# TensorE turns the identity in the waits of each stage's front, and the last stage's weights are made ready during the scan

**Trace summary.** One profiled execution on the slowest core, in us unless ns is written; L12 is line 12 of the kernel. 1 busy time (PEld: TensorE's weight loads), 2 busy tenths in 40 slices (PEclk: granted clock), 3 DMA queues, 4 the chain that ended last, 5 costly groups with the idle time before them and its releaser, 6 DMA issues. The chain is left out here.

```text
span 3274.2 us, 88570 instructions
## 1 busy us (share of the span) xinstructions
PE 3023.0 (92%) x34175; PEld 2461.8 (75%) x34175; DVE 2199.9 (67%) x5201; ACT 2009.3 (61%) x3697; POOL 926.0 (28%) x800
## 2 busy tenths in 40 slices
PE   8999999959999999999977999999999997878699
PEld 6888888737877877877866887787787786544598
DVE  5777777756666666666634778778778776664643
ACT  5777777647767667767733666666666675332353
POOL 3444444336555555655620000000000000110110
PEclk9999999969999999999988999999999999889699
DMA  2112111148887888887973111111111110741200
GB/s 79 58 59 66 62 58 58 38 104 151 150 136 145 150 136 148 152 146 140 173 197 119 34 41 53 47 41 47 54 41 47 47 34 24 230 141 52 88 20 26
DMA packets 664877, 294.34 MB, mean 90 GB/s; under 512 B 550747, under 2 KB 639792, under 8 KB 664576
## 3 DMA queue, kind: packets, MB, share of 16 engines
q1 hardware_dynamic: 626176, 237.71, 34.1%
q10 hardware_dynamic: 38400, 52.44, 4.8%
HBM read 125.95 MB, written 29.88 MB: 48 GB/s over the span
## 5 line engine op out<-in xcount | busy, mean ns | idle before, releaser
L1096 POOL TENSOR_TENSOR wide_parts<-wide_prob,wide_parts 128x1024 f16<-128x1024 f32 x256 | 548.7, 2143 | 398.1 <-ACT wide_parts L1282 329.9
L1385 DVE TENSOR_REDUCE wide_row_max<-wide_score 128x1 f32<-128x1024 f32 x256 | 312.7, 1221 | 163.2 <-PE wide_score L1130 161.6
L1130 PE MATMUL wide_score<-wide_kT,wide_qT 128*128 128x512 f32 x1536 | 413.1, 404 | 7.1 <-ACT wide_prob L1270 5.5
L1270 ACT ACTIVATE wide_prob<-wide_score,wide_neg_max 128x1024 f32<-128x1024 f32 x256 | 285.2, 1114 | 163.7 <-DVE wide_neg_max L1388 158.2
L641 ACT ACTIVATE mask_prob<-mask_prob,mask_row_min 128x256 f32<-128x256 f32 x512 | 232.1, 503 | 161.6 <-DVE mask_row_min L730 161.6
L1130 PEld LDWEIGHTS wide_score<-wide_kT,wide_qT 128*128 128x128 f32 x1536 | 277.1, 189 | 67.9 <-issue 8.9
L1282 ACT ACTIVATE wide_parts<-wide_prob 128x1024 f16<-128x1024 f32 x256 | 269.9, 1054 | 18.5 <-ACT wide_prob L1270 9.2
L2217 DVE TENSOR_REDUCE cell_row_max<-cell_score 128x8 f32<-128x512 f32 x192 | 131.2, 684 | 171.6 <-PE cell_score L1853 169.8
L1146 PE MATMUL wide_turn<-wide_probT,wide_v 128*128 128x256 f16 x1536 | 189.6, 273 | 2.8 <-DMA wide_probT<-wide_parts 2.8
L1146 PE MATMUL wide_pv<-wide_probT,wide_v 128*128 128x256 f16 x1536 | 190.3, 274 | 1.2 <-DMA wide_probT<-wide_parts 1.2
L111 POOL TENSOR_TENSOR cell_var_eps<-cell_mean_var,const_eps 128x4 f32<-128x4 f32 x8 | 1.6, 200 | 670.5 <-DVE cell_mean_var L105 670.5
(11 more groups left out here) (338 smaller groups left out, 6878.3 us busy)
## 6 DMA issues: line engine op xcount, KB each, us to landing
cell_w_stage<-cell_weights ACTq DMA_DIRECT2D x24, 768.0 KB, 6.0
mask_ctx<-in_ctx SPq DMA_DIRECT2D x32, 512.0 KB, 3.9
ctx_ctx<-in_ctx SPq DMA_DIRECT2D x32, 512.0 KB, 4.4
mask_mask<-in_mask_BxS_ik SPq DMA_DIRECT2D x32, 256.0 KB, 4.0
wide_probT<-wide_parts SPq DMA_TRANSPOSE x512, 3.3
cell_w_stage<-in_L_ffn_We ACTq DMA_DIRECT2D x24, 256.0 KB, 2.7
cell_w_stage<-in_L_ffn_Wo ACTq DMA_DIRECT2D x24, 256.0 KB, 3.1
mask_x_ln<-in_x SPq DMA_DIRECT2D x32, 128.0 KB, 2.1
```

The costliest lines, as they stand in the source:

```text
L1096: pool.tensor_tensor(parts[:, s % 2, LO, :], prob[:, s % 2, :], parts[:, s % 2, HI, :], ALU.subtract).then_inc(part_lo, 1)
L1130: mm = pe.matmul(score[:, s % 2, half * 512:(half + 1) * 512], qT[:, u_par, a, s * P:(s + 1) * P], kT[:, par, b, half * 512:(half + 1) * 5 ...
L1270: act.activation(prob[:, s % 2, :], score[:, s % 2, :], ACT.Exp, bias=neg_max[:, s % 2:s % 2 + 1], scale=SHARP, accum_out=row_sum[:, u_par ...
L1385: dve.tensor_reduce(row_max[:, one], score[:, s % 2, :], AX.X, ALU.max).then_inc(max_found, 1)
```

**Old kernel.**

- measured time, median of 3: 3278.88 us (3271.15 to 3282.62)
- time of the profiled execution: 3276.0 us
- its span: 3274.2 us
- PE (TensorE matmul) busy: 3023.0 us, 92%
- DVE (VectorE) / ACT (ScalarE) busy: 2199.9 us, 67% / 2009.3 us, 61%
- POOL (GpSimd) busy: 926.0 us, 28%
- first loads of wide, ctx to scan, scan to ffn: about 670, 2914 and 3029 us
- mean granted TensorE clock (share of full): 0.963

**Computes.**

```
mask: attention on ctx_1024, 16 heads of 16, masked, biases on q, k, v, o
wide: attention of all 4096 rows on one context, 8 heads of 128, scores stretched by 1.5 about their mean
cell: 6 nodes, each q,k,v = ew[c]*(node @ We + be), 8-head attention, act_w*o + q; then a layernorm
ctx:  softmax(x ctx^T) ctx, per batch
scan: delta = sigmoid(x W_t^T + b_t)*0.99 + 0.01;  Bu = x W_b^T + b_b
      h_t = exp(A*delta_t) * h_{t-1} + Bu_t  (over the 64 steps of a batch)
      y = (h W_c^T + b_c + x*D) W_o^T + b_o
ffn:  Wq = W + stop_gradient(clip(round(W/s), -128, 127)*s - W), s = max|W|/127
      lin(x, W, b, A, B) = x Wq^T + b + 2 * (x A^T) B^T
      y = lin(gelu(lin(x, fc)), proj)   (256 -> 1024 -> 256)
```

**Patch.** There are four parts. `keep_clock` issues transposes of the identity into a PSUM bank that nothing reads at that time; it is called at the front of every stage, and between the early blocks of wide, cell and scan. The small maxima of wide and ffn go over partitions by two TensorE transposes and a VectorE reduction. Cell's second input is turned through the accumulator banks, early, and its projections lie around the first input's softmax. Scan and ffn share x in SBUF, and all of ffn's weight preparation is issued inside scan's steps; the low parts of the split weights are subtracted on GpSimd, where VectorE did it before.

```diff
+def keep_clock(pe, ident, bank, count):
+    for _ in range(count):
+        pe.transpose(bank[:, 0:P], ident[:, :], ident[:, :])
...
+class FfnWeights:                       # x_all and all of ffn's weights, in SBUF for both stages
...
+    def tensor_max_rows(self, pe, bank):
+        pe.wait_ge(self.max_found, 2)
+        pe.transpose(bank[0:2, 0:P], self.amax[:, :], self.ident[:, :]).then_inc(self.max_turned, 1)
...
+    def gpsimd_lo(self, pool, first, end):
+        for n in range(first, end):
+            out, _, _, split = self.products[n]
+            pool.wait_ge(self.w_hi, n + 1)
+            pool.tensor_tensor(split[self.LO], out, split[self.HI].bitcast(F32), ALU.subtract).then_inc(self.w_lo, 1)
...
 stage_masked_attention, tensor:
+        keep_clock(pe, ident, score[0], 24)
...
 stage_wide_attention, gpsimd:
-        for n in range(2):
-            rstd_of(n)
-        for m in range(2):
-            pool.wait_ge(top_found, m + 1)
-            pool.partition_all_reduce(all_top[:, m:m + 1], top[:, m:m + 1], P, RMAX).then_inc(top_shared, 1)
-        for n in range(2, NBLK - 1):
+        for n in range(NBLK):
             rstd_of(n)
...
 stage_wide_attention, tensor:
+        keep_clock(pe, ident, pv_ps, 24)
         pe.wait_ge(c_loaded, 16)
...
         for n in range(NBLK):
+            if n == 1:
+                pe.wait_ge(top_found, 2)
+                pe.transpose(misc_ps[0:2, 0:P], top[:, :], ident[:, :]).then_inc(top_turned, 1)
+                pe.wait_ge(top_spread, 2)
+                pe.transpose(misc_ps[:, P:P + 2], top_row[:, :], ident[0:2, 0:2]).then_inc(top_shared, 1)
...
+            if n + 2 < NBLK:
+                keep_clock(pe, ident, pv_ps, 8)
...
 stage_cell, tensor:
+        keep_clock(pe, ident, score[ROW - 1], 24)
         pe.wait_ge(w_loaded, 16 * W_LOADS)
...
-        for X in range(2):
-            scores_free(X)
-            turn_input(X, X)
...
-            project_v(0, X)
-            project_k(0, X)
-            project_q(X * DH, 0, 0, X)
-            scores(X * DH, (X + 1) * 6)
+        keep_clock(pe, ident, score[ROW - 1], 16)
+        turn_input(0, 0)
+        keep_clock(pe, ident, score[ROW - 1], 8)
+        pe.wait_ge(set_lo, 2)
+        pe.wait_ge(proj_copied, DH)
+        project_v(0, 0)
+        project_k(0, 0)
+        project_q(0, 0, 0, 0)
+        turn_input(1, 1, acc)
+        scores(0, 6)
+        pe.wait_ge(proj_copied, 6 + DH)
+        project_q(DH, 0, 0, 1)
+        scores_free(1, DH)
+        project_k(0, 1)
+        scores_free(1)
+        project_v(0, 1)
+        scores(DH, 2 * 6)
...
 stage_scan, tensor:
+        keep_clock(pe, ident, ffn_banks[0], 24)
         pe.wait_ge(w_loaded, 16 * LOADS)
...
             pe.wait_ge(state_done, n + 1)
+            if n == 7:
+                ffn.tensor_turn(pe, ffn_banks, ffn.fc_turns, len(ffn.turns))
...
+            if n == 3:
+                ffn.tensor_share_max(pe, ffn_banks[2])
             if follows(n, 2):
                 norm.tensor_turn(pe, n + 2, True)
                 project_in(n + 2, j, False)
+            if n == 2:
+                ffn.tensor_max_rows(pe, ffn_banks[2])
+            if n == 4:
+                pe.wait_ge(ffn.quant_step, 1)
+                ffn.tensor_turn(pe, ffn_banks, 0, ffn.small_turns)
+            if n == 5:
+                ffn.tensor_turn(pe, ffn_banks, ffn.small_turns, ffn.fc_turns)
+            if n == 6:
+                ffn.tensor_low_rank(pe, ffn_banks, 0, ffn.fc_loras)
         for n in range(2):
             norm.tensor_turn(pe, n, n > 0)
             project_in(n, n, n == 0)
+            keep_clock(pe, ident, ffn_banks[0], 6 if n == 0 else 24)
         steps(pe, step)
+        ffn.tensor_low_rank(pe, ffn_banks, ffn.fc_loras, ffn.loras)
...
 stage_scan, vector, step n, between scan(n + 1) and finish(n):
+            if n in (1, 2):
+                ffn.vector_max(dve, n - 1)
+            if n == 3:
+                ffn.vector_spread_max(dve, ffn_banks[2])
+            if n == 4:
+                ffn.vector_quantise(dve, ffn_banks[2], 0)
+            if n == 5:
+                ffn.vector_straight_through(dve, 0)
+            if n == 6:
+                ffn.vector_straight_through(dve, 1)
             finish(n)
+            if n == 5:
+                ffn.vector_quantise(dve, ffn_banks[2], 1)
+            if n == 6:
+                ffn.vector_merge(dve, ffn_banks, 0, ffn.fc_loras)
+            if n == 7:
+                ffn.vector_merge(dve, ffn_banks, ffn.fc_loras, ffn.loras)
...
 stage_ffn, tensor:
+        keep_clock(pe, const["ident"], out_banks[1], 32)
         norm.tensor_turn(pe, 0, False)
-        pe.wait_ge(prep_copied, BEFORE_PROJ)
-        low_rank(0, FC_LORAS)
+        keep_clock(pe, const["ident"], out_banks[1], 24)
 stage_ffn, vector:
-        find_max(0)
...
-        quantise(1)
+        normalise(0)
+        normalise(1)
+        turned_lo(0)
         pairs(dve, step)
```

More of the change, by code:

```diff
@@ L902, in stage_wide_attention @@
     top = mem.sb("top", [P, 2])
-    all_top = mem.sb("all_top", [P, 2])
+    all_top = mem.sb("all_top", [2, 1])
+    top_row = parts[0:2, 0, 0, 0:2 * P].bitcast(F32)
     bound = mem.sb("bound", [P, 1])
@@ L953, in stage_wide_attention @@
     top_found = mem.sem("top_found")
+    top_turned = mem.sem("top_turned")
+    top_spread = mem.sem("top_spread")
     top_shared = mem.sem("top_shared")
@@ L1452, in find_top, with spread_top @@
             dve.tensor_reduce(top[0:of.shape[0], m:m + 1], of, AX.XY, ALU.max, apply_absolute_value=True).then_inc(top_found, 1)
+        def spread_top():
+            dve.wait_ge(top_turned, 1)
+            dve.tensor_reduce(all_top[:, :], misc_ps[0:2, 0:P], AX.X, ALU.max).then_inc(top_spread, 1)
+            dve.wait_ge(top_spread, 1)
+            dve.tensor_scalar(top_row[:, :], all_top[:, :].to_broadcast([2, P]), 1.0, None, ALU.mult).then_inc(top_spread, 1)
         def scale_values():
-            dve.wait_ge(top_shared, 2)
-            dve.tensor_tensor(bound[:, :], all_top[:, 0:1], all_top[:, 1:2], ALU.mult).then_inc(v_scaled, 1)
+            dve.wait_ge(top_shared, 1)
+            dve.tensor_scalar(bound[:, :], misc_ps[:, P:P + 1], CD / V_TOP, None, ALU.mult).then_inc(v_scaled, 1)
             dve.wait_ge(v_scaled, 1)
-            dve.tensor_scalar(v_up[:, :], bound[:, :], CD / V_TOP, 1e-30, ALU.mult, ALU.max).then_inc(v_scaled, 1)
+            dve.tensor_scalar(v_up[:, :], misc_ps[:, P + 1:P + 2], bound[:, :], 1e-30, ALU.mult, ALU.max).then_inc(v_scaled, 1)
             dve.wait_ge(v_scaled, 2)
@@ L1473, in _ @@
         find_top(1, w_v_all)
+        spread_top()
         stats_of(2)
@@ L1797, in ring_bank, with turn_input @@
             return ring[n % 2]
-        def turn_input(blk, X):
+        def turn_input(blk, X, banks=score):
             pe.wait_ge(norm.xn_ready, blk + 1)
@@ L1994, in _, with load_own @@
     def _(act):
+        def load_own(c):
+            for at, w in ((EDGE_AT, W_e[edge[c][0]]), (OUT_AT, W_o[c])):
+                act.dma_start(w_stage[:, at:at + MAT].rearrange("p (h o) -> p h o", h=DH), w.rearrange("(h p) o -> p h o", p=P)).then_inc(set_loaded, 16)
         act.wait_ge(be_ready, 1)
@@ L1998, in _ @@
             if n == 4:
+                load_own(0)
                 act.wait_ge(staged, 1)
@@ L2010, in load_set @@
         def load_set(c):
-            for at, w in ((EDGE_AT, W_e[edge[c][0]]), (OUT_AT, W_o[c])):
-                act.dma_start(w_stage[:, at:at + MAT].rearrange("p (h o) -> p h o", h=DH), w.rearrange("(h p) o -> p h o", p=P)).then_inc(set_loaded, 16)
+            load_own(c)
             act.dma_start(w_stage[:, FUSED_AT:SET], set_dram[c]).then_inc(set_loaded, 16)
         def split_own(number, c):
-            act.wait_ge(set_loaded, number * 48)
+            act.wait_ge(set_loaded, 32 if isinstance(number, int) and number == 1 else number * 48)
             for at, factor in ((EDGE_AT, ew_sb[:, 3 * c:3 * c + 1]), (OUT_AT, act_sb[:, c:c + 1])):
@@ L2054, in exp @@
             act.activation(prob[:, X, r, :], prob[:, X, r, :], ACT.Exp, scale=SCALE).then_inc(exp_done, 1)
[L2056 to L2069, removed]
+        copy_input(0, 0)
+        split_own(1, 0)
+        act.wait_ge(stage_stored[1], STORED)
+        copy_v(DH, 0)
+        copy_k(2 * DH, 0)
+        copy_q(0, 0, 0)
+        copy_input(6, 1, acc)
+        act.wait_ge(stage_stored[0], STORED)
+        act.dma_start(w_stage[:, FUSED_AT:SET], set_dram[0]).then_inc(set_loaded, 16)
+        copy_q(DH, 0, 0)
+        for r in range(ROW):
+            exp(0, r, 0)
+        copy_k(6 + DH, 0)
+        copy_v(6 + 2 * DH, 1)
         def copy_early(use):
@@ L2075, in _ @@
         copy_early(2 * DH)
-        split_own(1, 0)
+        act.wait_ge(set_loaded, 48)
         split_fused(1)
@@ L2207, in split_fused, with input_rest @@
             low(w_set[:, LO, FUSED_AT:SET], w_stage[:, FUSED_AT:SET], w_set[:, HI, FUSED_AT:SET]).then_inc(set_lo, 1)
-        def input_rest(blk, X):
+        def input_rest(blk, X, banks=score):
```

(156 more changed lines are left out.)

251 lines of the change are left out of this document (176 added, 75 removed).

**After the run.** New time over old: 0.9841, so faster.

The kernel with the change took 3224.4 us (median of 4, 3222.39 to 3225.56) against 3275.9 us before (median of 4, 3271.15 to 3282.62): ratio 0.9841, 95% interval 0.982 to 0.9861, 51.5 us faster. The 3278.88 us given ahead of the change, from which the forecast subtracts, is the median of the first three of those four runs. The forecast was 3219 us with a range of 3193 to 3243.

What follows compares the result with a forecast made beforehand. TensorE was taken to bound most of the kernel (92% busy), but not the changed fronts, where it waits or runs at half clock. Gains of 18, 7, 13, 16 and 6 us sum to 60: 3278.9 - 60 = 3219 us, range 3193 to 3243.

Steps and rivals of the forecast that it cites:

- the other fronts: Fronts of mask, cell's weight products and ctx: expected to give about 6 us together.
- Scan to ffn: From scan's last addition into ffn: new ffn about 28 us, saving 41; scan pays back 7.3 and 16; net gain 18 us.
- scan's clock: In scan, a window at clock 0.52 with TensorE busy 19.31 of 20 us: full clock counted as 7 us gained.
- The strongest case against: Preparation blocks scan's queues, scan grows 60 us, fronts give back half: about 3290 us; slower by over 0.3% had chance 0.02.
- Wide: Wide's front: without GpSimd's reduction the next normalisation starts about 11 us earlier, faster TensorE adds about 2; gain 13 us.
- Gain 16 us: Cell's front: second input turned early brings its scores about 12 us earlier, full clock in the projections some 4.
- full clock in the projections: Cell's front: the projections at full clock were to give some 4 us of cell's gain.

**Why the prediction was right, and where its terms missed.**

The forecast was 60 us faster, 3219 us, within 3193 to 3243; 3224.4 us was measured, 51.5 us faster. The way and the range were right. Two of its five terms, cell and the other fronts, were not.

**The main cause.** The largest part of the gain comes from work taken out of the kernel's end. ffn used to load x and its weights again and prepare them while its first block waited; now x stays in SBUF and the weights are prepared inside scan. With scan and ffn put back alone, the kernel took 3257.2 us, 32.8 more than the 3224.4. Some 10 of these are the dummies' (the transposes of the identity that only keep TensorE's clock up): without any dummy the two stages took 335.4 us, against 325.3 in the changed kernel and 359.6 before, so 24.2 us come from the moved work. Cell's old order alone cost 13.0 us (3237.4), and wide's GpSimd reduction alone 9.3 (3233.7). Leaving out every dummy, which the change is named for, cost the whole kernel 2.3 us (3226.7), hardly more than the runs differ among themselves: what the dummies gave in scan and ffn came with a longer body of cell.

**Scan to ffn: right, but mis-sized.** Foreseen were 41 us saved in ffn and 23 paid back in scan, net 18, and 7 from scan's clock. Without dummies ffn saved 40.5 us (204.3 against 244.8) and scan paid back 16.3 (131.1 against 114.8): its steps grew by some 13, and its bare end, from the last addition to ffn's first instruction, only from 4.4 to 7.8 us. The forecast took all 7.3 us of the low-rank products of W_proj as bare. But they begin while VectorE still finishes the last block, and before there was a closing wait of 4.4 us there as well. Scan's clock gave 8.0 us where 7 were foreseen. The first fc product, which the forecast took to stay at 13.6 us, stayed so without dummies (13.8) and took 11.5 with them; ffn as a whole gained 2.2 by them. The 28 us expected for the new ffn were added up too low, as a barrier of 4, a block of 11 and a product of 13.6 already make 28.6. Together the two stages saved 34.3 us (359.6 to 325.3) where 25 were forecast. The strongest case against, that the inserted preparation would make scan 60 us longer, did not come: scan grew by 8.3 us with dummies and 16.3 without.

**Wide: right, but for its smaller part.** Foreseen 13 us, measured 12.0; with the reduction put back wide took 10.8 us longer (1018.9 against 1008.1). It was never the reduction's shown 0.72 us that cost. The next block's normalisation stood behind it in GpSimd's queue and started at 693.8 us; with the reduction gone it started at 681.4. The 2 us allowed for a faster TensorE did not come: wide took 1008.1 us with dummies and without. For the place of such a reduction, the Trainium skill, page GPSIMD Engine Reference, section "Engine selection", names GPSIMD for reducing along the partition dimension. In this kernel the way through two transposes and a VectorE reduction over 2 partitions took 1.15 us from the start of the first transpose to the end of the second (676.90 to 678.05), and the measurement decides.

**Cell: the step "Gain 16 us" failed.** The front, up to the first output product, did get 15.5 us shorter, and the old order put back alone, with the later load and split of cell's first weights that belong to it, made it 13.2 longer (121.6 against 108.4 us). But the stage as a whole got only 6.3 shorter. The rest of cell, whose instructions the change does not touch, took 997.0 us instead of 987.9. TensorE stood at half clock for 25.8 us there, instead of 6.8, up to the last 40 us. Its busy time in the rest was 6.7 us longer and its idle time 2.4: the low clock is most of the 9.1 lost in this pair of executions. The falls come at the pipeline's waits, where one input's block ends. The same product of 12 matmuls, after a wait of 2.67 us in the changed kernel and of 2.00 us in the one before (timelines of the two):

```profile
2228.06 5.49 PE L2130 MATMUL cell_acc<-cell_oT,cell_w 128*128 128x512 f32 x12 [2.67 <-DVE cell_oT L2396]
```
```profile
2254.29 3.06 PE L1911 MATMUL cell_acc<-cell_oT,cell_w 128*128 128x512 f32 x12 [2.00 <-DVE cell_oT L2164]
```

The length of the wait does not settle it: at an earlier block the same product took 3.05 us after a wait of 2.68 in the kernel without dummies, and 5.49 after a wait of 2.66 in the one that left them out in cell alone.

The forecast took a stage behind its front to last as long as before. It can't be read from one profile how often the clock falls there: with the very same instructions in cell, two kernels, one without any dummies and one with dummies everywhere but in cell, stood at half for 6.9 and 20.4 us. In the four runs of the second the mean granted clock of the whole kernel lay between 0.974 (3227.2 us) and 0.979 (3218.8 us). The Trainium skill, page TensorE: Matmul & The Clock Gate, section "What's actually happening", says that the number of matmuls at the low clock differs from run to run of the same kernel, and these four runs agree with it.

The forecast's four further us for "full clock in the projections" hardly showed either: the first v product took 3.11 us with dummies and 5.46 without,

```profile
1740.71 3.11 PE L2057 MATMUL cell_score<-cell_w,cell_node 128*128 128x256 f32 x24 [0.57 <-DVE cell_node L2395]
```
```profile
1739.15 5.46 PE L2056 MATMUL cell_score<-cell_w,cell_node 128*128 128x256 f32 x24 [1.73 <-DVE cell_node L2394]
```

but it started 1.0 us later behind them, counted from cell's first load, the clock fell again a little later in the changed kernel (the transposes of the probabilities took 1.97 us against 1.09), and the whole front gained 0.4 us (108.8 to 108.4). That is less than fronts of the same code differ: 104.6 to 110.9 us in three kernels with this front and its dummies ahead of it.

**The other fronts: the step "about 6 us together" failed.** Mask gained 0.4 us and ctx lost 0.3; only cell's weight products came sooner, by about 2 us, and that is already in cell's front. In mask 24 dummies end at 6.6 us, the loads that TensorE's first work waits for are there at 9.5, and the window from 10 to 20 us had a clock of 0.50 where it had 0.84 before.

The sum by the profiles, before to after, is -0.4 - 12.0 - 15.5 + 9.1 + 0.3 + 8.3 - 42.7 = -52.9, the span's -52.8 but for rounding. The terms that were too high (cell 10, the other fronts 6, wide 1) outweigh the one that was too low (scan and ffn, 9). That the forecast came within some 8 us is in part luck, as errors of 17 us one way and 9 the other partly cancel.

**What stays open** is why the rest of cell got longer in every changed kernel that has dummies (993.7 to 1000.5 us, against 989.4 without any). Dummies in cell alone gave 12.2 us at half (kernel 3237.1 us), dummies everywhere but in cell 20.4 (kernel 3222.1), none 6.9 (3226.7). Neither place explains it, and no kernel was profiled twice. The clock is not all of it: with dummies in cell alone TensorE's busy time in the rest was only 0.4 us longer than without any, and its idle time 7.9.

**What to carry to other kernels.**

Look first for preparation that a stage does while its first block waits, and issue it in the slack of the stage ahead: here, without dummies, 40.5 us left ffn, and 16.3 were paid in scan. Keep the clock up only where TensorE's own matmuls set the pace right behind the wait, as in scan (8.0 us); where another engine does, as in wide, dummies gave nothing. A small instruction on an engine whose queue holds the next block's work costs the wait that it puts into the queue, not its own duration.

**What the runs showed that was not expected.**

GpSimd's PARTITION_ALL_REDUCE of one column of 128 partitions shows two instructions in 0.72 us, but the queue stood still for 6.0 us ahead of them, and the next instruction started 7.5 us after they began. The same instructions in cell took 989.4 and 999.4 us behind the front in two executions of different kernels. The kernel with dummies in cell alone took 10.5 us more than the one with none (3237.1 against 3226.7). Its profiled execution was 13.8 us longer, with 2.3 in cell's front, 8.2 in its rest and 3.6 in ctx, and 0.8 less in scan. In ctx, whose code is the same in both, VectorE waited 8.4 us for the first rows of x instead of 6.3, and TensorE was busy 1.8 us longer; why the load came later is not known.
